# Cross-attention and a quantised feed-forward layer on one core: GpSimd splits x earlier, and the passes over the weights are spread

### What is the reference?

```python
def layer(x, ctx):                       # x (2, 1024, 256), ctx (2, 77, 192), float32
    x = x + xattn(layernorm(x), ctx)     # 8 heads of 64, 77 keys, softmax, Wo and bo
    return x + ffn(layernorm(x))

def act_quant(x):
    scale = 127.0 / clip(max(abs(x), axis=-1), EPS)
    return clip(round(x * scale), -128, 127) / scale

def weight_quant(w):
    scale = 1.0 / clip(mean(abs(w)), EPS)
    return clip(round(w * scale), -1, 1) / scale

def bitlinear(x, w):
    return act_quant(x) @ weight_quant(w).T

def ffn(x):                              # 256 -> 1024 -> 256
    h = square(relu(bitlinear(x, w_gate))) * bitlinear(x, w_up)
    return bitlinear(h, w_down)
```

### Which lines change?

GpSimd splits tiles 4, 5 and 6 ahead of the first probabilities, tiles 7 to 9 in step 0, tile 10 behind the second group's inverse deviations, and 11 to 15 in steps 2 to 5. Two roundings are followed by their own narrowing at once (steps 6 and 10), the other passes move by one or two steps, and the last narrowing goes from step 14 to step 15. On VectorE the six clips go from steps 7, 8, 10, 11, 13 and 14 to steps 7, 8, 11, 12, 14 and, for the last, behind `ff_step(0, 0)` and the magnitudes of the last pair of tiles.

```diff
@@ GpSimd
-            SPLIT_IN = ((4,), (5,), (7, 8), (9, 10), (11, 12), (13, 14), (15,))
-            ROUND_IN = {6: 0, 7: 1, 8: 2, 10: 3, 12: 4, 13: 5}
-            NARROW_IN = {7: 0, 8: 1, 10: 2, 11: 3, 14: 5}
+            SPLIT_IN = ((7, 8, 9), (), (11, 12), (13,), (14,), (15,))
+            ROUND_IN = {6: 0, 7: 1, 10: 2, 11: 3, 12: 4, 14: 5}
+            NARROW_IN = {8: 1, 12: 3, 13: 4, 15: 5}
             for t in range(4):
                 split_x(t)
             invert_std(0)
+            for t in range(4, 7):
+                split_x(t)
             step(0, 0)
             step(1, 1)
             invert_std(1)
-            split_x(6)
+            split_x(10)
...
                 if t in ROUND_IN:
                     round_w(ROUND_IN[t])
-                if t == 12:
-                    narrow_w(4)
+                if t in (6, 10):
+                    narrow_w(ROUND_IN[t])
@@ VectorE
-                if t in (7, 8, 10, 11):
-                    clip_w((7, 8, 10, 11).index(t))
+                if t in (7, 8, 11):
+                    clip_w((7, 8, 11).index(t))
             for t in range(12, TILES):
                 step(t, t % 2)
-                if t in (13, 14):
-                    clip_w({13: 4, 14: 5}[t])
+                if t in (12, 14):
+                    clip_w({12: 3, 14: 4}[t])
...
             ff_step(0, 0)
             magnitude(TILES // 2 - 1)
+            clip_w(5)
             ff_step(1, 1)
```

### What did one profiled run look like?

How to read it: one execution, slowest core, us unless ns; L and a number is a source line. 1 busy time by engine, 2 the same in 40 slices (tenths; PEclk the granted TensorE clock), 3 DMA queues, 4 the chain that set the end, 5 groups by cost and what they waited for, 6 DMA issues and landing times.

```text
span 146.6 us, 3124 instructions
## 1 busy us (share of the span) xinstructions
PE 131.8 (90%) x936; PEld 107.2 (73%) x942; DVE 124.1 (85%) x277; ACT 118.3 (81%) x388; POOL 109.1 (74%) x158
## 2 busy tenths in 40 slices
PE   4899999999999999999998997966679999999682
PEld 4897869979999989989998876722435556555571
DVE  0066879897998999998899959989999999999972
ACT  3027999799999989989997997698778999997640
POOL 7029206659999999999985998298758989988530
PEclk9999999999999999999999999999999999999999
DMA  4999999800000000000000000002334465577523
GB/s 96 291 333 392 386 376 373 291 5 2 4 0 2 4 0 0 0 0 4 0 0 4 4 0 0 0 15 57 72 72 112 121 165 144 112 148 180 143 75 104
DMA packets 22065, 14.98 MB, mean 102 GB/s; under 512 B 14305, under 2 KB 20642, under 8 KB 22050
## 3 DMA queue, kind: packets, MB, share of 16 engines
q1 hardware_dynamic: 21842, 14.68, 34.1%
q10 hardware_dynamic: 208, 0.12, 0.3%
HBM read 9.29 MB, written 2.10 MB: 78 GB/s over the span
## 4 chain that ended last, share of the span: by engine, by line
PE 24%; DVE 16%; ACT 6%; issue 3%; POOL 1%; DVEq 0%; POOLq 0%
PE twin L1177 12%; PE twin L1211 7%; ACT expd L498 4%; DVE h_amax L909 3%; DVE h_sb L905 2%; DVE stats L714 1%; PE twin L1077 1%; PE twin L1158 1%; DVE twin L673 1%; DVE pt_lo L693 1%; DVE h_sb L897 1%; DVE w_q L732 1%; DVE h_unit_down L834 1%; POOL h_rounded L386 1%; PE twin L1148 1%
## 5 line engine op out<-in xcount | busy, mean ns | idle before, releaser
L498 ACT ACTIVATE expd<-twin,exp_bias,rstd 128x77 f32<-128x77 f32 x128 | 51.2, 437 | 1.3 <-DVE exp_bias L683 1.3
L1177 PE MATMUL twin<-w_q,xq_t 128*128 128x512 bf16 x108 | 27.1, 379 | 5.0 <-DVE h_sb L905 2.9
L498 ACT ACTIVATION_READ_ACCUMULATOR expd<-twin,exp_bias,rstd 128x1 f32 x128 | 29.0, 227 | 0.0
L386 POOL TENSOR_SCALAR h_rounded<-h_sb,h_mul 128x1024 f32<-128x1024 f32 (+1 forms) x16 | 17.6, 1103 | 7.7 <-DVE h_mul L922 6.9
L332 POOL TENSOR_TENSOR probs<-expd,inv_sum 128x512 f32<-128x512 f32 x16 | 16.8, 1053 | 8.4 <-DVE inv_sum L688 8.4
L1077 PE MATMUL twin<-bw_hi,pt_hi 128*128 128x256 f32 x80 | 20.4, 290 | 0.4 <-DVE x_sb L708 0.4
L1177 PEld LDWEIGHTS twin<-w_q,xq_t 128*128 128x128 bf16 x112 | 9.4, 97 | 15.0 <-issue 5.4
L1077 PE MATMUL twin<-bw_lo,pt_hi 128*128 128x256 f32 x80 | 19.8, 283 | 0.0
L909 DVE TENSOR_REDUCE h_amax<-h_sb 128x1 f32<-128x1024 f32 x16 | 19.4, 1215 | 0.0
L568 ACT ACTIVATE g_sq<-g_relu 128x1024 f32<-128x1024 f32 x14 | 14.8, 1058 | 4.8 <-DVE h_sb L905 4.8
L905 DVE TENSOR_TENSOR h_sb<-twin,g_sq 128x1024 f32<-128x1024 f32 x14 | 17.0, 1217 | 0.0
(11 more groups left out here) (124 smaller groups left out, 309.4 us busy)
## 6 DMA issues: line engine op xcount, KB each, us to landing
xt_sb<-x_t SPq DMA_DIRECT2D x4, 512.0 KB, 10.8
x_sb<-x SPq DMA_DIRECT2D x8, 256.0 KB, 9.6
out<-x_sb SPq DMA_DIRECT2D x16, 128.0 KB, 2.1
w_sb<-wg_t SPq DMA_DIRECT2D x1, 1024.0 KB, 10.5
w_sb<-wu_t SPq DMA_DIRECT2D x1, 1024.0 KB, 12.7
w_sb<-wd_t SPq DMA_DIRECT2D x1, 1024.0 KB, 15.3
wq_sb<-wq_t SPq DMA_DIRECT2D x1, 512.0 KB, 6.0
wo_sb<-wo SPq DMA_DIRECT2D x1, 512.0 KB
```

The source lines that it names most:

```text
L386: pool.tensor_scalar(h_rounded[:, u, 0:n], h_sb[:, u, 0:n], h_mul[:, u:u + 1], MAGIC, ALU.mult, ALU.add).then_inc(hr_done, 1)
L498: last = act.activation(expd[:, u, h * CTX:(h + 1) * CTX], ps[:, col:col + CTX], ACT.Exp, bias=exp_bias[:, u, h:h + 1], scale=rstd[:, bass ...
L1177: last = pe.matmul(ff_place(t, kind)[:, f * HF:(f + 1) * HF], xq_t[:, u, k, :], w_q[:, 2 * kind + k, f * HF:(f + 1) * HF], start=(k == 0), ...
```

### What were the times without the change?

| what | us |
|---|---|
| median of 3 runs | 147.27 (146.76 to 147.37) |
| profiled execution, its own time | 148.4 |
| profiled execution, span | 146.6 |
| TensorE (PE) busy in the span | 131.8 (90%) |
| VectorE (DVE) busy | 124.1 (85%) |
| ScalarE (ACT) busy | 118.3 (81%) |
| GpSimd (POOL) busy | 109.1 (74%) |
| split of one tile on GpSimd | 0.40 + 0.73 |
| GpSimd busy between 31 and 74 us | 42.04 of 43 |

### Faster or slower?

Change in run time: +1.4%.

The changed kernel takes 149.14 us (148.82 to 149.31) against 147.18 us (146.76 to 147.37) of the kernel before in the same session: 1.0135 times, 95% interval 1.0107 to 1.0163, about 2.0 us slower. It lies above the range of the prediction.

A forecast was written before the change was run, and what follows sets the result against it. No engine was far ahead in attention; ScalarE's 2.2 us wait was the ceiling of a less loaded GpSimd's gain there. Gains of 1.2 and 0.9 us (2.1 us) cancel 2.2 us lost at the feed-forward start: 147.3 us, between 145.8 and 148.9 us.

The forecast's parts named there:

- a gain of 2.1 us: In the attention steps: 1.2 us from the early splits and about 0.9 us from the clip moved behind step 11.
- the products behind the wait: At the feed-forward start: the gate product of tile 3 behind the last clip was taken as 1.0 us.
- the late clip would hold the products of tile 3, wait for GpSimd's pass, and be made up nowhere: Feed-forward start: last clip ends at 101.4 us, 0.3 us behind GpSimd's pass; 2.2 us lost, TensorE gapless behind it.
- leaving step 10 a clip less: Attention: the 0.94 us clip leaves an unbroken run of VectorE work for behind step 11, gaining about 0.9 us.
- the early splits are worth 1.2 us: Attention, 31 to 75 us: with four tiles' splits and one weight pass taken out, GpSimd stops being late, gaining 1.2 us.
- the early splits cost nothing ahead of the second probabilities: Waits added before the second probabilities fall while ScalarE is busy with a sum over a weight, and are absorbed.

The follow-up runs named there:

- the spread passes: The changed kernel with the splits of x in their old places and the last clip ahead of tile 1's second half; 146.77 us against 146.92 us.
- The first filling: The changed kernel with 42 unread identity products where TensorE waits for the last clip; 152.79 us against 146.97 us, 1.0435 times.

### Why was the prediction wrong?

The main cause: the last of the six clips of the weights was put to a place in VectorE's list that is reached 4 us after TensorE is through with tile 2 (97.72 against 93.7 us), and TensorE may not start tile 3 without it. TensorE stood still for 5.24 us. With the rest of the change kept and this one clip put into an idle place of VectorE, ahead of the second half of tile 1, the kernel took 145.69 us instead of 149.14 us, below the 146.97 us of the kernel before; with this clip late and nothing else changed it took 150.04 us. The prediction saw this loss, but as 2.2 us and cancelled by a gain of 2.1 us. Two steps failed: the products behind the wait were priced at full clock, and the gain in the attention was counted too high.

- **That the late clip would hold the products of tile 3, wait for GpSimd's pass, and be made up nowhere: right.** It was forecast to end 1.0 us behind the magnitudes and it ended 98.82 - 97.80 = 1.02 us behind them (taking 0.66 us from 97.14 us). Filled with unread products that kept TensorE busy, the late clip cost 2.39 us between the magnitudes and VectorE's product of tile 3; the forecast was 2.2 us (its own places, 104.7 and 102.40 us, give 2.3). Nothing was made up behind it: TensorE's products of tile 6 began 5.25 us after that product of VectorE in the changed kernel (108.35 - 103.10) and 5.24 us after it before (107.64 - 102.40).

- **That the products behind the wait take 1.0 us: wrong, and this term was missing.** After 5.24 us without work TensorE's granted clock was 0.50 (1.2 GHz) from 98.9 to 102.6 us, four products took 1.86 us instead of 1.02 us, and VectorE's product of tile 3 came another 0.87 us later. With 21 unread products in the gap the clock stayed at 1.00 and the four took 1.04 us. So the loss was 3.25 us and not 2.2 us. In the kernel before the gap at this place is 1.10 us, and the granted clock stayed at 1.00. The Trainium skill, in "TensorE: Matmul & The Clock Gate", Part 1, says that an idle TensorE falls back to half its clock and has to be busy for a while to get it back; the trace agrees, with 0.50 behind the gap and 1.00 again from 104 us.

- **That leaving step 10 a clip less would save 0.9 us: right in kind, too large.** VectorE was indeed in an unbroken run there: before, the exponentials of tile 14 waited 0.55 us for VectorE's exponent biases, and in the changed kernel they follow ScalarE's copies without a wait. From TensorE's transposes of tile 11 to those of tile 13 it was 8.97 us before and 8.37 us after, 0.60 us gained: about what ScalarE had waited, and not the clip's 0.9 us. The clip and GpSimd's passes were moved together, and no run parts them. Without the early splits the spread passes also lost 0.65 us from tile 6 to tile 7, of which 0.29 us were left at tile 9; with them alone (and the last clip early) the kernel took 146.77 us against 146.92 us.

- **That the early splits are worth 1.2 us: the mechanism was right, the size too large.** GpSimd stopped being late, and TensorE lost its gaps: it was busy for 14.00 of 14.00 us from 46 to 60 us and from 60 to 74 us, with the early splits alone as well. But from TensorE's transposes of tile 5 to those of tile 9 that was 17.19 us before and 16.42 us after, 0.77 us less, and 0.70 us less with the early splits alone; that kernel took 146.69 us against 146.97 us.

- **That the early splits cost nothing ahead of the second probabilities: borne out in the changed kernel's trace, not in others.** GpSimd waited 2.02 us there for the third part of x (tiles 8 to 11) to be loaded, and TensorE's second transposes still came 6.31 us after the first, as before. But in that execution the first probabilities came late, 11.97 us after the first split. In the three other traced kernels with the same order up to that place they came after 11.3 us, GpSimd waited 2.8 to 2.9 us for x, and the second transposes came 6.8 to 6.9 us after the first; 0.3 us of it was still there at tile 5. So the wait was absorbed in that trace by luck.

So in place of 2.1 us gained and 2.2 us lost, 1.28 us were gained (146.97 to 145.69 us, with the last clip early) and 3.25 us lost, which leaves 1.97 us; measured were 1.96 us (149.14 against 147.18 us). Of the 1.8 us by which the forecast missed, some 0.8 us are gain that did not come, 0.87 us the clock, and 0.2 us the wait. Had the clock stayed up, the kernel would still have been slower than before: with the gap filled it took 148.47 us against 146.92 us.

### What carries over to other kernels?

When an operation is moved to a later place in an engine's list, first look for the engine that waits for it and when that engine comes to its wait; here the wait of 5.24 us on TensorE cost 2.39 us by itself and 0.87 us more by the slow products behind it. A pass of 0.4 us that nothing can start without belongs in an idle place of its engine, ahead of the moment it is needed, and away from GpSimd's large passes. When passes are taken from an engine that feeds others, measure the gain at the engine that waits, and not at the one that is relieved: between the probabilities of tiles 11 and 13 GpSimd itself shows 0.1 us gained (8.91 to 8.81 us), where TensorE gained 0.60 us. And a pass packed into an earlier step costs time where its engine has no lead: two passes in one step delayed the next tile by 0.65 us, and by next to nothing once other work had been taken out of the steps ahead.

### What did the runs show of the hardware?

The same clip (128x1024 bfloat16, in place) took 0.41 us where GpSimd was idle at its start and 1.10 us where it started 0.3 us after the start of one of GpSimd's passes over 1,024 elements: it ended 0.28 us after the end of that pass. The clip of 0.94 us in the kernel before also ended 0.28 us after GpSimd's pass, so the forecast of this held. The Trainium skill's page "SBUF — State Buffer", section "Who interferes with whom", says that an operation of VectorE that uses both of its ports and an operation of GpSimd lock each other out for a whole instruction; the two durations agree with it, and no run here shows the lock by itself. With the clip of 0.41 us GpSimd's next pass is recorded as starting 0.12 us before the clip's end, and it took its usual 1.12 us.

Not expected: a float32 product of 128x128 by 128x128 shows in the trace as two records, and one after another they took 0.115 us each (4.85 us for 42 records), 0.23 us a product. The first filling had been sized by half of that, 4.6 us for 42 products, and took 9.54 us.
